# First attention of a hybrid transformer layer: order of the first loads, their buffers, and the opening barrier

## What was changed

SyncE's first issues are now two token tiles, the constant CID, two value weight blocks, a token tile, the other six weight blocks and the fourth token tile. The other seven constants and the four small loads behind them (TRI, LNC) follow. Each weight block goes to a part of its own in two tiles that are free at this time (WU0, XO), with a semaphore of its own, and GpSimd casts from there after the statistics of the second tile instead of the third. The barrier at the start is gone: TensorE alone waits for all constants, and VectorE waits for TensorE's signal before it sets the ones in VB, which stand ahead of the statistics of the third token tile. The second attention keeps its code.

```diff
--- before.py
+++ after.py
@@ -37,6 +37,39 @@
 
 def rows_ap(t, rows, dims):
     return bass.AP(t, 0, [[t.ap().ap[0][0], rows]] + dims)
+
+
+def vw_stage(g, d):
+
+    return g["WU0" if d < 4 else "XO"][:, d % 4 * D:(d % 4 + 1) * D]
+
+
+def first_loads(s, g, S, S0, consts):
+
+    dr = g["dr"]
+
+    def xin(j):
+        s.dma_start(g["AXIN"][:, j * D:(j + 1) * D],
+                    bass.AP(dr["x"].tensor, j * 128 * D, [[D, 128], [1, D]])
+                    ).then_inc(S["ldx%d" % j], 16)
+
+    def vw(d):
+        s.dma_start(vw_stage(g, d), bass.AP(dr["wqkv"].tensor, d * 128 * 3 * D + 2 * D,
+                                            [[3 * D, 128], [1, D]])
+                    ).then_inc(S["ldf%d" % d], 16)
+
+    xin(0)
+    xin(1)
+    s.dma_start(g["CID"][:], dr["cid"]).then_inc(S0["ldin"], 16)
+    vw(0)
+    vw(1)
+    xin(2)
+    for d in range(2, DC):
+        vw(d)
+    xin(3)
+    for nm, dst in consts:
+        if nm != "cid":
+            s.dma_start(g[dst][:], dr[nm]).then_inc(S0["ldin"], 16)
 
 
 def opr_at(c, gr):
@@ -488,7 +521,8 @@
     wv, ww = (dr["wqkv"], 3 * D) if P.causal else (dr["wv"], D)
     wq, wk = (dr["wqkv"], dr["wqkv"]) if P.causal else (dr["wq"], dr["wk"])
     wo = dr["wouta"] if P.causal else dr["wo"]
-    n_w = 0 if P.causal else DC
+    n_w = DC
+    base = DC if P.causal else 0
 
     def xload(n):
         s.dma_start(XIN[:, (n % 4) * D:(n % 4 + 1) * D],
@@ -497,8 +531,7 @@
 
     def wload(ap):
         nonlocal n_w
-        if n_w >= 2:
-            s.wait_ge(S["wcast"], n_w - 1)
+        s.wait_ge(S["wcast"], n_w - 1)
         s.dma_start(WST[:, (n_w % 2) * D:(n_w % 2 + 1) * D], ap
                     ).then_inc(S["ldw%d" % (n_w % 2)], 16)
         n_w += 1
@@ -535,10 +568,8 @@
     for j in range(TT):
         if j >= 4:
             s.wait_ge(S["xn"], j - 3)
-        xload(j)
-        if j == 3 and P.causal:
-            for d in range(DC):
-                wload(bass.AP(wv.tensor, d * 128 * ww + 2 * D, [[ww, 128], [1, D]]))
+        if j >= 4 or not P.causal:
+            xload(j)
         if j == 5:
             qk(0)
         if j == 8:
@@ -897,11 +928,12 @@
 def attn_pool(p_, g, S, SF, SB_, which):
     P = Plan(which)
     WST, WV, WQK, LC, RS, SQ = (g[n] for n in ("WST", "WV", "WQK", "LC", "RS", "SQ"))
-    n_w = 0 if P.causal else DC
+    n_w = DC
+    base = DC if P.causal else 0
 
     def cast(dst):
         nonlocal n_w
-        p_.wait_ge(S["ldw%d" % (n_w % 2)], 16 * (n_w // 2 + 1))
+        p_.wait_ge(S["ldw%d" % (n_w % 2)], 16 * ((n_w - base) // 2 + 1))
         p_.tensor_copy(dst, WST[:, (n_w % 2) * D:(n_w % 2 + 1) * D]).then_inc(S["wcast"], 1)
         n_w += 1
 
@@ -952,9 +984,10 @@
 
     for j in range(TT):
         xrs(j)
-        if j == 2 and P.causal:
+        if j == 1 and P.causal:
             for d in range(DC):
-                cast(WV[:, d * D:(d + 1) * D])
+                p_.wait_ge(S["ldf%d" % d], 16)
+                p_.tensor_copy(WV[:, d * D:(d + 1) * D], vw_stage(g, d)).then_inc(S["wcast"], 1)
         if j == 5:
             qk(0)
         if j == 8:
@@ -1192,6 +1225,8 @@
         v.wait_ge(S["lambc"], 1)
         v.tensor_copy(g["LAMN"][:], MB[0][:, 0:1])
         v.drain().then_inc(S["mev0"], 1)
+    if P.causal:
+        v.wait_ge(SB_["bar_tensor"], 1)
     v.memset(free_ap(VB, 0, [[P.vst, TT], [P.gw, P.vst // P.gw], [1, 1]]), 1.0)
     xstat(2)
     xcol(0)
@@ -1597,7 +1632,7 @@
              "ldo7", "xvar", "xpow", "xrs", "xn", "xtr", "xcol", "wcast", "vproj", "vev", "proj",
              "pjev", "sq", "nrm", "nmax", "btr", "bdiag", "bbc", "bmax", "bpow", "bias",
              "mev0", "mev1", "score", "exp", "mask", "pv", "ofree", "onorm", "otr", "epi",
-             "oproj", "oadd", "ocopy", "ldu0", "ldu1", "ldu2", "ldu3", "wabe", "wabs", "wacc", "wsum",
+             "oproj", "oadd", "ocopy", "ldf0", "ldf1", "ldf2", "ldf3", "ldf4", "ldf5", "ldf6", "ldf7", "ldu0", "ldu1", "ldu2", "ldu3", "wabe", "wabs", "wacc", "wsum",
              "wround", "wsign", "wclip", "ldv0", "ldv1", "ldv2", "ldv3", "ldv4", "ldv5",
              "wst0", "wst1", "wst2", "wst3", "lamsum", "lamexp", "lam", "lambc", "ovar", "opow", "ors"]
 FFN_SEMS = ["ldx0", "ldx1", "ldw1_0", "ldw1_1", "ldw1_2", "ldw1_3", "ldw2_0", "ldw2_1",
@@ -1729,8 +1764,7 @@
         with nc.Block() as block:
             @block.sync
             def _(s):
-                for nm, dst in consts:
-                    s.dma_start(g[dst][:], dr[nm]).then_inc(S0["ldin"], 16)
+                first_loads(s, g, SA, S0, consts)
                 for k in range(2):
                     s.dma_start(g["TRI"][:, k * 128:(k + 1) * 128],
                                 bass.AP(dr["cmask"].tensor, 384, [[896, 128], [1, 128]])
@@ -1739,8 +1773,7 @@
                     s.dma_start(g["LNC"][:, k:k + 1],
                                 bass.AP(dr[nm].tensor, 0, [[1, 128], [1, 1]])
                                 ).then_inc(S0["ldin"], 16)
-                s.wait_ge(S0["ldin"], n_in)
-                barrier(s, "sync", SB_, 1)
+                s.sem_inc(SB_["bar_sync"], 1)
                 attn_sp(s, g, SA, SF1, "a", "x", "xa")
                 for e in ENGS[1:]:
                     s.wait_ge(SB_["bar_" + e], 2)
@@ -1760,14 +1793,13 @@
 
             @block.vector
             def _(v):
-                v.wait_ge(S0["ldin"], n_in)
                 v.memset(g["SR2"][:], 0.0)
                 v.memset(g["ONES"][:], 1.0)
                 v.memset(g["RS"][:, 8:9], -0.5)
                 v.memset(g["RS"][:, 9:10], 0.5)
                 v.memset(g["MAG"][:, 0:1], MAGIC)
                 v.memset(g["MAG"][:, 1:2], -MAGIC)
-                barrier(v, "vector", SB_, 1)
+                passed(v, "vector", SB_)
                 attn_dve(v, g, SA, SF1, SB_, "a")
                 passed(v, "vector", SB_)
                 ffn_dve(v, g, SF1, SB_, 2, MIXPOS, POS + 2)
@@ -1779,7 +1811,7 @@
 
             @block.scalar
             def _(s):
-                barrier(s, "scalar", SB_, 1)
+                passed(s, "scalar", SB_)
                 attn_act(s, g, SA, SF1, SB_, "a")
                 passed(s, "scalar", SB_)
                 ffn_act(s, g, SF1, SB_, 2, MIXPOS, POS + 1)
@@ -1791,7 +1823,8 @@
 
             @block.tensor
             def _(t):
-                barrier(t, "tensor", SB_, 1)
+                t.wait_ge(S0["ldin"], n_in)
+                passed(t, "tensor", SB_)
                 attn_pe(t, g, SA, SF1, SB_, "a")
                 passed(t, "tensor", SB_)
                 ffn_pe(t, g, SF1, SB_, 2, MIXPOS, POS)
@@ -1803,7 +1836,7 @@
 
             @block.gpsimd
             def _(p):
-                barrier(p, "gpsimd", SB_, 1)
+                passed(p, "gpsimd", SB_)
                 attn_pool(p, g, SA, SF1, SB_, "a")
                 passed(p, "gpsimd", SB_)
                 ffn_pool(p, g, SF1, SB_, 2, MIXPOS, POS, SA)
```

## The computation

```python
x = x + attn_a(layernorm(x), W_qkv, W_out)          # causal, 16 heads of 64
x = x + ffn(layernorm(x), w1, conv_w, conv_b, w2)   # ternary weights, 1024 -> 4096 -> 1024
x = x + attn_b(layernorm(x), Wq, Wk, Wv, Wo, ...)   # differential attention, 8 heads
x = x + ffn(layernorm(x), w1, conv_w, conv_b, w2)   # the same weights again

def attn_a(inputs, W_qkv, W_out):                   # inputs (8, 2048, 1024), W_qkv (1024, 3072)
    q, k, v = jnp.split(inputs @ W_qkv, 3, axis=-1)
    # reshaped to (b, 2048, 16, 64)
    score = jnp.einsum('bihd,bjhd->bijh', q, k) / 64 ** 0.5
    masked_score = score * mask + 1e+30 * (mask - 1.0)
    wmat = softmax(masked_score, axis=2)
    return jnp.einsum('bijh,bjhd->bihd', wmat, v).reshape(b, 2048, 1024) @ W_out
```

## The kernel as it stood

| what | value |
|---|---|
| time, median of 3 | 2497.8 us (2497.67 to 2504.57) |
| time of the profiled execution | 2496.88 us |
| its span (slowest core, core 7) | 2495.3 us |
| spans of the 8 cores | 2476.5 to 2495.3 us |
| TensorE busy over the span | 2190.2 us (88%) |
| ScalarE, VectorE, GpSimd busy | 1769.6, 1557.7, 600.6 us |
| mean granted TensorE clock, by core | 0.952 to 0.960 |
| busy in the first 45 us: TensorE, VectorE, ScalarE, GpSimd | 7.14, 9.22, 4.90, 11.32 us |
| busy from 45 to 60 us: TensorE | 15.00 us |

### Its profile

The page is one execution under the profiler, slowest core; times in us unless marked ns, Lnnn a source line. Parts: engine busy times, 40 slices in busy tenths (PEclk is TensorE's granted clock), DMA queues, the critical chain, the costliest instruction groups (busy, mean ns, idle before and its releaser), DMA issues.

```text
span 2495.3 us, 54592 instructions; the slowest of 8 cores (2476.5 to 2495.3 us)
## 1 busy us (share of the span) xinstructions
PE 2190.2 (88%) x17540; PEld 1257.4 (50%) x17540; DVE 1557.7 (62%) x3383; ACT 1769.6 (71%) x2363; POOL 600.6 (24%) x572
## 2 busy tenths in 40 slices
PE   3978888869799999996889999999997989999998
PEld 1434433434565555553445555555554555555553
DVE  2467788826787878772525454454435788788772
ACT  2557778874577777774459999999993677777765
POOL 2232212202222222323222222222101322222322
PEclk9999989979899999998899999999998989999999
DMA  7566666645401111003411000000214601111000
GB/s 209 183 197 209 206 200 216 199 136 178 179 10 52 52 52 44 35 35 132 148 59 35 19 19 18 19 2 2 62 43 144 230 16 52 52 52 43 35 35 34
DMA packets 102999, 227.09 MB, mean 91 GB/s; under 512 B 8130, under 2 KB 57412, under 8 KB 101700
## 3 DMA queue, kind: packets, MB, share of 16 engines
q1 hardware_dynamic: 102724, 223.61, 27.5%
HBM read 181.64 MB, written 41.94 MB: 90 GB/s over the span
## 4 chain that ended last, share of the span: by engine, by line
PE 59%; DVEq 10%; DVE 9%; issue 8%; ACT 8%; DMA 3%; POOL 1%; SPq 1%; ACTq 1%; POOLq 0%
PE f_y L1384 13%; PE f_h L1368 11%; PE s L700 7%; PE o0b L722 5%; ACT PR L862 5%; PE m0b L660 4%; PE s L648 4%; PE s L795 4%; DVEq L1546 3%; PE o1b L722 3%; PE m0a L660 2%; PE o2b L722 2%; DVE T L1544 2%; ACT HS L1454 1%; DVE XRES L1533 1%
## 5 line engine op out<-in xcount | busy, mean ns | idle before, releaser
L862 ACT ACTIVATE PR<-s,LC 128x1024 bf16<-128x1024 f32 (+1 forms) x832 | 839.6, 1068 | 159.9 <-PE s L700 118.8
L1368 PE MATMUL f_h<-XQT,W1T 128*128 128x258 bf16 x4096 | 545.4, 279 | 39.1 <-DVE U L1547 32.8
L1384 PE MATMUL f_y<-W2T,HQ 128*128 128x512 fp8e4 x2048 | 523.6, 385 | 43.9 <-DVE XRES L1533 32.7
L1368 PEld LDWEIGHTS f_h<-XQT,W1T 128*128 128x128 fp8e4 x4096 | 402.6, 99 | 196.5 <-issue 62.0
L1437 ACT ACTIVATE T<-f_h,CONVB,CONVP 128x256 f32<-128x256 f32 x512 | 285.6, 558 | 253.1 <-PE f_h L1368 248.3
L700 PE MATMUL s<-QT,KT 64*128 64x512 bf16 (+3 forms) x1664 | 325.2, 386 | 48.4 <-ACT PR L862 44.9
L1544 DVE SCALAR_TENSOR_TENSOR T<-f_h,CONVP,T 128x256 f32<-128x256 f32 x512 | 245.0, 478 | 170.9 <-ACT T L1437 155.3
L1498 POOL TENSOR_TENSOR HS<-HS,SB 128x1024 f32<-128x1024 f32 x128 | 253.4, 2010 | 342.1 <-ACT SB L1476 342.1
L1384 PEld LDWEIGHTS f_y<-W2T,HQ 128*128 128x128 bf16 x2048 | 195.6, 98 | 233.2 <-issue 85.0
L1547 DVE SCALAR_TENSOR_TENSOR U<-f_h,CONVP,T 128x256 f32<-128x256 f32 x512 | 247.6, 484 | 39.6 <-issue 1.7
L1446 ACT ACTIVATE HS<-U 128x256 f32<-128x256 f32 x512 | 219.5, 429 | 39.2 <-DVE U L1547 38.4
(11 more groups left out here) (166 smaller groups left out, 2559.9 us busy)
## 6 DMA issues: line engine op xcount, KB each, us to landing
WU<-w SPq DMA_DIRECT2D x64, 512.0 KB, 5.5
AXIN<-w SPq DMA_DIRECT2D x44, 512.0 KB, 4.7
AXIN<-x SPq DMA_DIRECT2D x24, 512.0 KB, 5.9
WST<-wqkv SPq DMA_DIRECT2D x24, 512.0 KB, 7.8
AXIN<-xb SPq DMA_DIRECT2D x24, 512.0 KB, 4.3
W1T<-w1q SPq DMA_DIRECT2D x8, 1024.0 KB, 14.4
W2T<-w2q SPq DMA_DIRECT2D x8, 1024.0 KB, 6.4
XRES<-xa SPq DMA_DIRECT2D x8, 1024.0 KB, 5.4
```

What stands on the lines that cost most here:

```text
L862: s.activation(free_ap(PR, (n % PRING) * 1024 + r * 128, w), free_ap(SC[n % 2], r * 128, w), AF.Exp, scale=0.125, bias=LC[:, 28 + c % 2:29 ...
L1368: mm = t.matmul(g["f_h%d" % turn_bank(at, ("h", n))][:, 0:XW], W1T[:, d * DH + ch * 128:d * DH + (ch + 1) * 128], XQT[:, x0 + d * XW:x0 + ...
L1384: mm = t.matmul(g["f_y%d" % (2 * k + half)][:], HQ[:, (m % QRING) * TCH + k * 128:(m % QRING) * TCH + (k + 1) * 128], W2T[:, ch * D + half ...
```

## Expected

Until 44 us the kernel was taken as bound by loads; constants by 27 us, first projection from near 30 to 35.5 instead of 47.97, gain 12.5 us, almost whole at the end: 2485.5 us, range 2480 to 2492.

## Timing with the edit

The edit hardly moved the run time (-0.4%).

| | before | after |
|---|---|---|
| time, median of 8 runs each | 2501.02 us | 2491.97 us (2486.66 to 2494.18) |
| ratio, with its 95% interval | | 0.996 (0.9941 to 0.9979) |
| last cast of a value weight block ends, mean of 8 cores | 42.2 us | 24.6 us |
| second projection of values starts, mean of 8 cores (range) | 46.7 us (44.4 to 49.2) | 38.0 us (37.1 to 38.7) |
| first norms start (end of the head), mean of 8 cores | 126.7 us | 117.9 us |

The change makes the kernel faster by 0.4% (0.2 to 0.6%), about 9 us of 2501. One of the eight executions before, at 2631.97 us, ran in the chip's slower state and is left out of the ratio. The head ends 8.8 us earlier. The marker used from here on is the start of the second projection of values, the first moment at which TensorE has all that it needs.

A forecast was written before the change was run, and what follows sets the result against it.

The forecast's parts named there:

- The change takes the weight blocks off the path: Head of the first attention: queue full from first issue, 6.5 MB in 23 us; blocks land by 25 us, constants by 27.
- The even rate of 284 GB/s: First loads of the head: twelve loads of 0.52 MB and the constants, about 6.5 MB, take 23 us at this rate.
- the strongest way to no change: Eight cores pulling get 201 GB/s, constants land at 36 us, first projection ends 44.5, time 2495 us; within 0.3%: 0.17.
- The first projection starts near 30 us: Head: TensorE waits for constants (27 us); 2.6 us pass from the ones in VB to the first transpose's copy.
- The first projection takes 5.5 us: First projection of values: nine matmuls at the slow rate (4.0 us) and seven at the fast (1.5 us), ending at 35.5.
- The sum of 12.5 us: Gain at the end of the first projection of values: 35.5 us instead of 47.97.
- The gain reaches the end almost whole: After the first projection: later loads are issued earlier too and TensorE is the bound, so almost all 12.5 us remain.

## Review

### Why the prediction was right only in part: the loads were forecast well, the way from them to the end of the first projection was sized too small

The head of the first attention, in one table (us, means of the 8 cores of one profiled execution each):

| kernel | last weight cast ends | second projection of values starts | distance | head ends | mean span | ratio of the time to before |
|---|---|---|---|---|---|---|
| before | 42.2 | 46.7 | 4.6 | 126.7 | 2490.1 | |
| the change | 24.6 | 38.0 | 13.4 | 117.9 | 2485.5 | 0.996 (0.9941 to 0.9979) |
| own buffers, constants first, barrier kept | 32.0 | 36.4 | 4.4 | 116.4 | 2481.6 | 0.9964 (0.9948 to 0.9981) |
| early start without barrier, two slots, constants ahead of block three | 33.3 | 37.8 | 4.5 | 117.7 | 2481.1 | 0.9958 (0.9944 to 0.9972) |
| the change, constants ahead of block three | 27.9 | 32.5 | 4.6 | 112.5 | 2475.2 | 0.993 (0.9912 to 0.9948) |
| the change, TensorE waits for one constant, VectorE not for TensorE | 23.9 | 28.3 | 4.4 | 109.1 | 2472.0 | 0.9921 (0.9904 to 0.9938) |

The marker in what follows is the third column, the start of the second projection of values. Core 7 is the slowest core of the profile.

**The main cause.** The kernel got 0.4% faster because the eight value weight blocks no longer wait for slots or for the constants: their last cast ends 17.6 us earlier (42.2 to 24.6). In the kernel before, the last load waits for a slot, lands, and is cast (its chain of waits, core 7):

```profile
36.90 5.77 DMA WST<-wqkv
...
42.79 1.05 POOL WV L905
```

Only 8.7 us of that reach TensorE, since the same change puts all constants but one behind the blocks and lets TensorE begin only when the last of them is there. On core 7 the last cast ended at 24.7 us, the constant landed at 27.3, and the first matmul of the projection started at 31.45. In the kernels whose TensorE is free before the weights are there it works behind the casts and the distance is 4.4 to 4.6 us; here it is 13.4. With TensorE waiting for the one constant that it needs, and VectorE no longer for TensorE, 9.7 us more were gained at the marker and the ratio was 0.9921 instead of 0.996.

**The change takes the weight blocks off the path** (forecast: weights landed by 25 us, constants by 27, since a queue that is full from 1 us moves 6.5 MB at 284 GB/s). Right: the last block's cast started at 23.66 us on core 7 and the constants landed at 27.30. The even rate of 284 GB/s was less right: it was 143 GB/s up to 5 us, 239 from 5 to 10 and 297 to 329 from 10 to 25, and the two errors about cancelled. The rate of 201 GB/s, which the forecast had named as the strongest way to no change, did not come. The forecast also saw that TensorE waits for the constants and that VectorE holds the third tile's statistics for it; the kernel without these two waits stood 9.7 us earlier at the marker.

**The first projection starts near 30 us.** It was 31.45, so this step came out 1.45 us short. Its sum was 27 us for the constants and 2.6 us from VectorE's ones in VB to the end of the first transpose's copy, read from the kernel before. The 2.6 us held: 28.63 to 30.50 + 0.69 is 2.56. The step that failed is the one between the two, put at nothing: from the constant's landing (27.30) by way of TensorE's signal to the ones in VB (28.63) passed 1.33 us. The rest is small: the constant landed 0.3 us later than forecast, the matmul came 0.26 us after the copy, and the forecast had rounded 29.6 up to 30.

**The first projection takes 5.5 us** (nine matmuls slow, seven fast, as the nine after the last cast were slow before). This term was too small: it took 6.51 us on core 7, and 5.50 to 6.51 on the eight cores, 5.97 in the mean. On core 7 the weight loads stand 0.42 to 0.43 us apart up to 37.37 us, so nearly all sixteen matmuls were slow; on core 3, the fastest, about nine were, as forecast. The nine had been read as the length of the slow stretch, but they were what was left after the last cast: in the kernel before, TensorE had done the other seven already, singly behind the casts and no faster (0.58 us each). A TensorE that works behind the casts has only 3.6 to 4.0 us left on core 7 after the last one. Why the slow stretch ended earlier on some cores than on others is not shown.

**The sum of 12.5 us.** Core 7 gained 10.0 us (end of the first projection 47.97 to 37.96), short by the 1.45 us and the 1.0 us of the two steps above. The mean over the cores was 8.7 us at the marker, because the rows came from the slowest core: before, the cores stood between 44.4 and 49.2 us at the marker and core 7 was the second latest; after, they stand between 37.1 and 38.7, so the late ones gain most. In the kernels with own buffers the cores lie 1.5 to 2.8 us apart at the marker, in the two with slots 3.7 and 4.9 us; why is not shown.

**The gain reaches the end almost whole.** This held over the kernels that were run: against before, the head ended 8.8, 10.3, 9.0, 14.2 and 17.6 us earlier (in the order of the table). The mean span of the cores, taken over several executions of each kernel (12 of the kernel before, 4 to 8 of each other), was 8.6, 9.6, 10.3, 16.6 and 19.3 us shorter. In the table, which has the profiled executions alone, the change's 4.7 us come from the longest of its eight.

**The time itself.** The forecast was 2485.5 us, with a range up to 2492; 2491.97 was measured, 0.03 us inside it. Of the 6.5 us between them, 3.3 are the gain (about 12.3 us forecast, 9.05 measured between the medians) and 3.2 are the kernel before, which had been measured at 2497.8 us for the forecast and took 2501.02 beside the change. That the time still lay in the range is luck in part.

**Two parts, each worth the whole.** Own buffers alone gave 10.3 us at the marker, early start alone 8.9 us, the change with both 8.7 us, and both with the constants ahead of block three 14.3 us. The parts add up only in part even then, as both shorten the same wait for the weights. No run separates how much of the 9.7 us belongs to TensorE's wait for the constants and how much to VectorE's wait for TensorE. The rows allow an estimate. In the kernel before, where VectorE was not held, the first transpose was copied 1.9 us after it had started (21.73 + 0.69 - 20.54); this is its row:

```profile
20.54 2.14 PE L636 MATMUL xt<-CID,XB 128*128 128x128 bf16 x16 [20.54 <-ACT XB L815]
```

With the change the same took 3.4 us (30.50 + 0.69 - 27.76), as the statistics that had been held back stood ahead of the copy. By this estimate about 1.5 us of the 9.7 would be VectorE's and the other 8 TensorE's.

### What to carry to other kernels

When loads are moved to the front, something moves to the back, and the small constants that an engine waits for in one lump can be the most expensive thing to move (9.7 us here): give the one that is needed first its own semaphore, or issue the small ones after the first tiles and before the bulk. An engine that works behind its loads, block by block, has a short tail after the last block (here 4.4 to 4.6 us); one that is released only when all is there pays the whole stage, slow start included (here 13.4 us). When one wait hangs on another, give the handing on a term of its own in the sum (here 1.3 us). Take the terms of such a sum from several cores, since the slowest core's wait is not the mean one.

### What the runs showed of the hardware

- **A full queue slows the issuing engine.** In the kernel before, twelve small loads were issued from 1.07 to 6.44 us. Behind twelve blocks of 512 KB, eleven of them took from 9.12 to 21.29 us, with single issues of 1.4 to 1.8 us (CONESCOL, LQK, CONVB); ahead of six of the blocks they took from 4.83 to 11.81. In the kernel before the same constant CONVB took 0.43 us to issue, against 1.82. What stands behind the constants in SyncE's list is held up too: the fifth token tile was issued at 21.46 us (37.32 in the kernel before). The row of CONVB in the kernel before; the one of the change stands in its timeline above:

```profile
4.12 0.43 SPq L1733 DMA_DIRECT2D CONVB<-convb  x1
```

- **A small load takes longer to land behind large ones.** The constant LNC, 0.5 KB, took 2.76 us from issue to landing in the kernel before, where only small loads were under way, and 6.81 us behind the blocks. The Trainium skill (DMA: Bandwidth & Descriptors, "Issuing engines are not separate DMA queues") says that the loads of all issuing engines run on the same 16 DMA engines and interleave; by that, issuing the constants from another engine would save SyncE's time but not a place in the transfers. No run here issued them from another engine.
- **TensorE's slow rate does not show in the granted clock of these stretches.** The clock column says 1.00 from 30 to 35 us, where the matmuls of 512 columns took 0.41 us each in the mean, after an idle stretch broken only by 16 transposes. From start to start it was 0.43 us for the early matmuls, by the distance of their weight loads, and 0.22 for the later ones. The Trainium skill (TensorE: Matmul & The Clock Gate, "Wait — 56ns, not 53.3ns?") gives 426.7 ns from start to start at 1.2 GHz and 215.7 ns at 2.4 GHz for 512 columns. The distances agree with it (0.43 us, and 3.45 us for 16 is 0.216), the column doesn't show the difference; in such stretches the distances decide.
